# AdaLN block with linear attention and top-2 experts on one core: batch 0's output matrix a step later, and unit 0's transposes, router and gates in another order

## What was changed

On batch 0 the output matrix's product, scaling and both halves of its split are each done one step later, and the masks are spread over two steps; batch 1's are likewise shifted in the second part. Unit 0's transposes go into bank 1, within the last attention step; its square, its high and its low part follow there. Unit 14's state is made before V of unit 15, and unit 15's state after the first expert matmuls of unit 0. Four of 18 filling matmuls go, and batch 1's key sum is taken before unit 1's router. VectorE copies that sum after the gating of unit 0, and takes unit 1's statistics after unit 0's first gate steps. GpSimd and ScalarE take unit 0's hidden parts ahead of other work. The arithmetic is the same.

```diff
--- before.py
+++ after.py
@@ -268,6 +268,10 @@
 
             return any(u.nth(j) for j in range(UPB + 1, UPB + 4))
 
+        def norm_bank(u):
+
+            return bank[1] if u.nth(0) else bank[0]
+
         def place_e(u):
 
             return 0 if u.h else 2
@@ -526,18 +530,23 @@
                                  ALU.subtract).then_inc(e_gTr, 1)
 
             def step_e(u):
+                if u.nth(0):
+                    lo_e(u, 0)
                 if u.plus(1):
                     exp_gates(u.plus(1))
+                if u.nth(0):
+                    lo_e(u, 1)
                 if u.nth(-1):
+                    rstd_e(unit(1))
                     make_prod(u.plus(4))
                 if u.plus(4):
                     make_qz(u.plus(4))
-                if u:
+                if u and not u.nth(0):
                     lo_e(u, 0)
                 if u.plus(1):
                     lo_gates(u.plus(1))
                     wait_alone(pool, met_g, e_gTr, u.count(1, 2))
-                if u:
+                if u and not u.nth(0):
                     lo_e(u, 1)
                 if u.plus(2):
                     norm_e(u.plus(2))
@@ -564,7 +573,6 @@
             pipeline(gp, step_a, 3, 4, UPB)
             norm_e(u0)
             make_qz(unit(2))
-            rstd_e(unit(1))
             add_ksum(unit(NU - 1))
             pipeline(gp, step_e, -1, 6, NU - 6)
 
@@ -647,7 +655,7 @@
                 if u.nth(0):
 
                     act.wait_ge(modrow_read, 2)
-                if u.nth(6):
+                if u.nth(7):
 
                     act.wait_ge(f_ready, B)
                 wait(act, e_h, u.count(1, 0))
@@ -656,6 +664,15 @@
                                          bias=neg_mr[:, 2 + u.h, t:t + 1], scale=rstd[:, 2 + u.h, t:t + 1])
                 last.then_inc(e_xn, 1)
 
+            def hi_e(u):
+
+                wait(act, e_tp, u.count(1, 1))
+                if u.nth(1):
+                    act.wait_ge(a_v, NU - 1)
+                wait(act, e_f1, u.count(NP, -NP))
+                ac.activation(tr_hi[:, place_e(u), :, :].rearrange("p c n -> p (c n)"), norm_bank(u)[:, :], ACT.Copy)\
+                  .then_inc(e_hi, 1)
+
             def square(u):
 
                 wait(act, e_h, u.count(1, 1))
@@ -665,7 +682,7 @@
                                   accum_out=h_n2[:, u.h, t:t + 1]).then_inc(e_sq, 1)
 
             def step_a(u):
-                if u.nth(UPB + 3):
+                if u.nth(UPB + 4):
                     hi_m(0, bank[1])
                 negative_part(u, 0)
                 if u.plus(1):
@@ -673,6 +690,9 @@
                 if u.plus(1) and cast_late(u.plus(1)):
                     cast_activations(u.plus(1))
                 exp_qk(u, 0)
+                if u.nth(NU - 1):
+                    square(unit(0))
+                    hi_e(unit(0))
                 negative_part(u, 1)
                 exp_qk(u, 1)
                 if u.nth(UPB + 6):
@@ -683,8 +703,6 @@
                     normalise(u.plus(2))
                 if u.nth(UPB + 4):
                     hi_o(unit(0))
-                if u.nth(NU - 1):
-                    square(unit(0))
                 keep_v(u)
                 if u.plus(1) and weights_late(u.plus(1)):
                     cast_weights(u.plus(1))
...
@@ -747,6 +756,8 @@
                     hi_o(u.plus(3))
                 if u:
                     hi_hid(u, 0)
+                if u.nth(0):
+                    hi_hid(u, 1)
                 if u and not u.nth(0):
                     gelu(u, 1)
                 if u.nth(-1):
@@ -772,11 +783,10 @@
                     hi_e(u.plus(2))
                 if u:
                     hi_hid(u, 3)
-                if u.nth(3):
+                if u.nth(4):
                     hi_m(1, bank[7])
 
             pipeline(ac, step_a, 0, 2, UPB)
-            hi_e(u0)
             pipeline(ac, step_e, -1, 6, NU - 4)
 
         @block.tensor
@@ -848,11 +858,12 @@
                 qk(u, 0)
                 if u.nth(NU - 1):
                     attend(unit(1))
+                    tp_e(unit(0))
                 if u.plus(1) and not u.nth(0):
                     tp_a(u.plus(1))
                 if u.nth(UPB + 1):
                     sum_k(0, bank[0][:, 0:E])
-                if u.nth(UPB + 2):
+                if u.nth(UPB + 3):
                     make_m(0, bank[1])
                 if u.nth(UPB + 4):
                     tp_o(unit(0))
@@ -863,8 +874,10 @@
                     tp_a(u.plus(1))
                 if u.nth(UPB + 5):
                     attend(unit(0))
+                if u.nth(NU - 1):
+                    kv(u.plus(-1))
                 v(u)
-                if u.plus(-1):
+                if u.plus(-1) and not u.nth(NU - 1):
                     kv(u.plus(-1))
 
             u0 = unit(0)
@@ -919,7 +932,7 @@
                 pe.wait_ge(d_wo, 16)
                 pe.wait_ge(f_kvm, b + 1)
                 if b:
-                    pe.wait_ge(e_sq, 12)
+                    pe.wait_ge(e_sq, 14)
                 for c in range(NC):
                     last = te.matmul(to[:, c * E:(c + 1) * E], kv_m[:, c, :], wo_sb[:, c, :], start=True, stop=True)
                 last.then_inc(f_m, 1)
@@ -952,9 +965,9 @@
             def tp_e(u):
 
                 wait(pe, e_h, u.count(1, 1))
-                if u.plus(1):
+                if u.plus(1) and not u.nth(0):
                     wait(pe, o_x1, u.count(1, 2))
-                transposes(nat[:, 1, :, :], bank[0]).then_inc(e_tp, 1)
+                transposes(nat[:, 1, :, :], norm_bank(u)).then_inc(e_tp, 1)
 
             def route(u):
                 h = place_e(u)
@@ -977,6 +990,7 @@
                 if u.nth(0) and p == 0:
 
                     pe.wait_ge(w_ready, NU)
+                    pe.wait_ge(a_fm, 2 * NU - 1)
                 if u.nth(0) and p == NP - 1:
 
                     pe.wait_ge(a_hf, NU)
@@ -1039,6 +1053,7 @@
                     first(u, 0)
                 if u.nth(-1):
                     first(u.plus(1), 0)
+                    kv(unit(NU - 1))
                 if u.plus(3):
                     tp_o(u.plus(3))
                 if u and not early:
@@ -1069,8 +1084,9 @@
                 if u.plus(2):
                     tp_e(u.plus(2))
                 if u.nth(-1):
-                    fill(bank[6], 11)
-                if u.nth(3):
+                    fill(bank[6], 7)
+                    sum_k(1, bank[6][:, 0:E])
+                if u.nth(4):
                     make_m(1, bank[7])
                 if u and not u.nth(0):
                     second(u, 0)
@@ -1078,12 +1094,8 @@
                     second(u, 1)
                 if u.plus(2):
                     route(u.plus(2))
-                if u.nth(-1):
-                    sum_k(1, bank[6][:, 0:E])
 
             pipeline(te, step_a, 2, 4, UPB)
-            tp_e(u0)
-            kv(unit(NU - 1))
             pe.wait_ge(b2_ready, 3)
 
             pe.wait_ge(route_ready, 1)
@@ -1243,23 +1255,22 @@
                 dve.wait_ge(f_ksum, b + 1)
                 ve.tensor_copy(ksum_row[:, b, :], sums).then_inc(f_ksrow, 1)
 
-            def mask_kv(b):
+            def mask_kv(b, c):
 
                 dve.wait_ge(f_ksrow, b + 1)
                 dve.wait_ge(a_acc, UPB * (b + 1) + 1)
 
                 wait(dve, f_m, b)
-                for c in range(NC):
-                    for half in HALVES:
-                        rows = slice(half, half + 64)
-                        last = ve.scalar_tensor_tensor(kv_b[rows, c, :],
-                                                       ksum_row[rows, b, c * P + half:c * P + half + 64],
-                                                       bv_sb[rows, c:c + 1], kv_acc[rows, b, c, :], ALU.mult, ALU.add)
+                for half in HALVES:
+                    rows = slice(half, half + 64)
+                    last = ve.scalar_tensor_tensor(kv_b[rows, c, :],
+                                                   ksum_row[rows, b, c * P + half:c * P + half + 64],
+                                                   bv_sb[rows, c:c + 1], kv_acc[rows, b, c, :], ALU.mult, ALU.add)
                 last.then_inc(f_step, 1)
 
             def place_kv(b):
 
-                dve.wait_ge(f_step, b + 1)
+                dve.wait_ge(f_step, NC * (b + 1))
                 for half in HALVES:
                     rows = slice(half, half + 64)
                     mask = head_mask[rows, half:half + 64].rearrange("p (o n) -> p o n", o=1).to_broadcast([64, NC, 64])
...
@@ -1406,9 +1417,13 @@
                 if u.nth(0):
                     gate(u, 0)
                     gate(u, 1)
+                    keep_ksum(1, bank[6][:, 0:E])
                 if u.plus(1):
                     gates_a(u.plus(1))
-                if u.nth(4):
+                if u.nth(-1):
+                    stats_e(unit(1))
+                    add_kv(unit(NU - 1))
+                if u.nth(5):
                     lo_m(1, bank[7])
                 if u.plus(4) and not u.nth(-1):
```

(25 more changed lines are left out.)

## The computation

```python
# x: (2, 2048, 256); c: (2, 256); 16 heads of 16; 8 experts 256 -> 128 -> 256
mod = (silu(c) @ wmod).reshape(2, 6, 1, 256)
sa, ca, ga, sb, cb, gb = (mod[:, i] for i in range(6))
ga, gb = (sign(g) * max(abs(g), 0.25) for g in (ga, gb))
# attention, linear in the sequence
h = layernorm(x) * (1 + ca) + sa
Q, K, V = h @ Wq.T + bq, h @ Wk.T + bk, h @ Wv.T + bv     # by heads
Q, K = elu(Q) + 1, elu(K) + 1
KV, K_sum = einsum("bshd,bshe->bhde", K, V), K.sum(axis=1)
Z = 1 / (einsum("bshd,bhd->bsh", Q, K_sum) + 1e-6)
x = x + ga * (einsum("bshd,bhde,bsh->bshe", Q, KV, Z) @ Wo.T + bo)
# experts
h = layernorm(x) * (1 + cb) + sb
logits = unit(h) @ unit(centroids).T + h @ w_route.T      # unit: divided by its norm
gates = softmax of the two largest of the 8 logits, else 0
x = x + gb * sum_e gates[e] * (gelu(h @ w1[e] + b1[e]) @ w2[e] + b2[e])
```

## The kernel as it stood

| | |
|---|---|
| time, median of 3 runs | 367.12 us (366.62 to 367.13) |
| the profiled execution's own time | 367.11 us |
| its span | 365.0 us |
| PE, TensorE matmul, busy | 348.8 us (96%) |
| DVE, VectorE, busy | 287.4 us (79%) |
| POOL, GpSimd, busy | 263.0 us (72%) |
| ACT, ScalarE, busy | 234.3 us (64%) |

### Profiler output for the unedited kernel

One profiled execution on the slowest core, in us unless ns is written; L12 is line 12 of the kernel. 1 busy time (PEld: TensorE's weight loads), 2 busy tenths in 40 slices (PEclk: granted clock), 3 DMA queues, 4 the chain that ended last, 5 costly groups with the idle time before them and its releaser, 6 DMA issues.

```text
span 365.0 us, 8829 instructions
## 1 busy us (share of the span) xinstructions
PE 348.8 (96%) x2780; PEld 326.2 (89%) x2780; DVE 287.4 (79%) x820; ACT 234.3 (64%) x516; POOL 263.0 (72%) x374
## 2 busy tenths in 40 slices
PE   7999999989999987899999999999999999999995
PEld 7877888878888876889999999999999999999895
DVE  4778777776757779989989898898898988886754
ACT  4486787887877754658466485684674855855541
POOL 3457999978975757787877988889889877655210
PEclk9999999999999999999999999999999999999999
DMA  7942630000000032142131422422324214224211
GB/s 264 331 158 79 210 90 0 2 1 2 0 2 4 1 118 73 46 145 86 63 110 41 144 88 61 135 79 78 108 55 128 87 58 144 89 59 145 97 50 57
DMA packets 23714, 31.79 MB, mean 87 GB/s; under 512 B 2289, under 2 KB 14205, under 8 KB 23681
## 3 DMA queue, kind: packets, MB, share of 16 engines
q1 hardware_dynamic: 23240, 31.34, 27.7%
q10 hardware_dynamic: 440, 0.04, 0.1%
HBM read 27.04 MB, written 4.34 MB: 86 GB/s over the span
## 4 chain that ended last, share of the span: by engine, by line
PE 58%; DVE 11%; POOL 7%; issue 4%; ACT 3%; DVEq 0%; POOLq 0%; ACTq 0%
PE bank L788 17%; PE bank L789 16%; PE bank L790 16%; PE bank L796 3%; DVE hid_g L1335 2%; PE bank L966 2%; DVE gT_f L1391 1%; PE bank L843 1%; POOL hid_pair L500 1%; PE bank L820 1%; PE bank L1007 1%; POOL rstd L389 1%; ACT hid_pair L739 1%; DVE bank L1313 1%; DVE den L1286 1%
## 5 line engine op out<-in xcount | busy, mean ns | idle before, releaser
L732 ACT ACTIVATE bank<-bank,cols_sb 128x256 f32<-128x256 f32 x128 | 51.4, 439 | 44.5 <-PE bank L790 44.3
L788 PE MATMUL bank<-tr_hi,w_hi 128*128 128x256 f32 x256 | 73.4, 287 | 0.7 <-DVE hid_g L1335 0.7
L789 PE MATMUL bank<-tr_lo,w_hi 128*128 128x256 f32 x256 | 72.3, 282 | 0.0
L790 PE MATMUL bank<-tr_hi,w_lo 128*128 128x256 f32 x256 | 72.1, 282 | 0.0
L788 PE MATMUL bank<-w_hi,hid_pair 128*128 128x256 f32 x252 | 70.6, 280 | 0.1
L790 PE MATMUL bank<-w_hi,hid_pair 128*128 128x256 f32 x252 | 70.4, 279 | 0.0
L789 PE MATMUL bank<-w_lo,hid_pair 128*128 128x256 f32 x252 | 70.4, 279 | 0.0
L500 POOL TENSOR_TENSOR hid_pair<-hid_g,hid_pair 128x512 fp32r<-128x512 f32 x42 | 54.3, 1294 | 7.1 <-ACT hid_pair L739 3.3
L788 PEld LDWEIGHTS bank<-tr_hi,w_hi 128*128 128x128 f32 x256 | 48.8, 191 | 1.0 <-DVE hid_g L1335 0.9
L790 PEld LDWEIGHTS bank<-tr_hi,w_lo 128*128 128x128 f32 x256 | 48.8, 191 | 0.0
L789 PEld LDWEIGHTS bank<-tr_lo,w_hi 128*128 128x128 f32 x256 | 48.8, 191 | 0.0
(11 more groups left out here) (161 smaller groups left out, 934.9 us busy)
## 6 DMA issues: line engine op xcount, KB each, us to landing
g_bc<-g_dram SPq DMA_DIRECT2D x64, 256.0 KB, 3.5
x_sb<-in_x SPq DMA_DIRECT2D x16, 256.0 KB, 3.2
out<-x_sb SPq DMA_DIRECT2D x15, 256.0 KB, 2.3
early<-in_wmod SPq DMA_DIRECT2D x3, 512.0 KB, 6.8
q_sb<-in_w SPq DMA_DIRECT2D x2, 512.0 KB, 6.4
q_sb<-in_w SPq DMA_DIRECT2D x1, 1024.0 KB, 9.4
mod_row<-mod_dram SPq DMA_DIRECT2D x1, 1024.0 KB, 6.2
q_sb<-in_wqkvT SPq DMA_DIRECT2D x2, 384.0 KB, 5.2
```

Of the source, the lines that this page charges most:

```text
L732: last = ac.activation(half, half, ACT.Gelu, bias=b1_sb[:, e:e + 1])
L788: te.matmul(out_ap, l_hi, r_hi, start=start, stop=False, skip_group_check=shared)
L789: te.matmul(out_ap, l_hi, r_lo, start=False, stop=False, skip_group_check=shared)
L790: return te.matmul(out_ap, l_lo, r_hi, start=False, stop=stop, skip_group_check=shared)
```

## Measured

New time over old: 0.9961, so close to no change.

| | before | after |
|---|---|---|
| time, median of 15 runs each | 367.51 us | 365.89 us (365.04 to 366.96) |
| ratio after to before | | 0.9961, 95% interval 0.9949 to 0.9974 |
| the profiled execution's own time | 367.11 us | 365.83 us |
| its span | 365.0 us | 364.0 us |
| TensorE busy | 348.8 us | 347.0 us |

The kernel is 0.39% faster, 1.4 us by the ratio and 1.6 us by the medians. The forecast was 3.6 us, and the time lies above the range of 362.0 to 365.3 us. VectorE has the same 820 instructions and yet is busy 2.8 us longer; that is the trace to follow. In the profiled execution of the kernel after, TensorE's granted clock was 0.65 between 9 and 18.5 us, far ahead of the first changed instruction; at 77.44 us it is only 0.18 us behind the kernel before, so this is not where the gain went.

A forecast was written before the change was run, and what follows sets the result against it. TensorE was taken to bound the kernel, so only removing its waits or an earlier meeting with VectorE wins time. 367.1 - 1.1 (output matrix) - 2.5 (seam) = 363.5 us, 8 times in 10 between 362.0 and 365.3.

The forecast's parts named there:

- the seam between the attention part and the expert part: Where attention meets experts: earlier router, and gating before the key sum, bring the matmuls after the gate 2.5 us forward.
- the first term: Attention part: the product of batch 0's output matrix starts 1.15 us late behind its masks; moving it wins 1.1 us.
- a step later the masks are done long before: Attention part: one step later, batch 0's product no longer waits for its masks, so 1.1 us is taken off.
- the lead of the seam reaches the end: Expert part: few TensorE waits remain, so the 2.5 us won at the seam should last to the kernel's end.
- the router: At the seam: with unit 0's transposes inside the last attention step, the router can start about 1.6 us earlier.
- the transposes behind the attention add: Expert part: the transposes at 130.84 us wait for VectorE's add at 130.06, and come some 1.3 us earlier.
- the matmuls behind the first gate: Expert part: the matmuls at 135.07 us, which wait 0.68 us for unit 0's gating, come 2.5 us earlier in all.
- The risk named for the other side: ScalarE's square and cast and GpSimd's hidden remainders, moved ahead, delay VectorE by more than the seam wins: 368.2 us.

## Afterwards

### Why the prediction was right about the seam and wrong about the output matrices

The forecast was 363.5 us, a gain of 3.6 us made of 1.1 us from batch 0's output matrix and 2.5 us from the seam between the attention part and the expert part. The measured gain is 1.4 us by the ratio of 0.9961 (medians 365.89 and 367.51 us). The direction came out right, but only because the seam won more than the matrices lost: the sign of the first term was wrong.

**The main cause.** Moving the output matrices was forecast to win 1.1 us and costs 0.8 us: with that part alone in the kernel before, it took 368.33 us against 367.58 us (ratio 1.0022, 1.0009 to 1.0035). The new order at the seam alone took 365.13 us, a gain of 2.4 us. Each output matrix starts with six small VectorE instructions, four masks and two that place the masked state. They read two tensors from SBUF, and such an instruction is held while GpSimd runs a large one that also reads SBUF. Spread over two steps, they meet GpSimd's sums and products in both. The six of batch 0 took 4.47 us instead of 2.57 us. With one operand of each in PSUM, all else as changed, they took 1.71 us beside the same GpSimd work, and the kernel took 364.73 us, a gain of 3.1 us.

**The step that failed first: "a step later the masks are done long before".** The last two masks come behind the feature maps of the next step, and the two placing instructions there took 2.01 us instead of 0.59 us. They ended at 87.63 us, and TensorE's product waited 0.89 us for them, against 1.15 us before. In the kernel before GpSimd is idle beside the placing, and nothing in the forecast asked what it does in the new place. The forecast also took the 1.15 us off without a term for the next wait behind it. With the product gone from the step, TensorE comes to unit 11's matmuls 2.0 us earlier. GpSimd's low part for them ends only 1.0 us earlier (84.52 against 85.54 us), so TensorE waited another 0.54 us. In GpSimd's program this low part stands behind small instructions that wait for statistics, and VectorE takes these behind the first masks, which were held until 80.20 us; with the operands in PSUM this wait is gone as well. So 1.15 us of waits became 1.43 us; the distance of two fixed points around them grew from 14.08 to 14.40 us, and fell to 12.70 us with the operands in PSUM.

**The step that failed second: the lead of the seam reaches the end.** It was argued from few TensorE waits in the expert part. But the masks of batch 1 are spread as well, in the steps of units 2 and 3, and the forecast gave them no term. VectorE's time for them and their placing rose from 2.67 to 3.65 us: one mask in each of the two steps took 1.2 us instead of 0.28 us beside GpSimd's 1.3 us product. TensorE's lead over the kernel before fell from 1.80 us at unit 2 to 1.01 us at unit 11. With that product put behind four small GpSimd instructions in these two steps, the masks were not held, the lead grew from 1.39 to 1.96 us, and the kernel gained 2.6 us over the kernel before instead of 1.4 us. With batch 1's matrix put back instead, it gained 1.9 us.

**What held.** The seam was sized at 2.5 us and measured 2.4 us alone (interval of the ratio 0.9916 to 0.9954, 1.7 to 3.1 us); its trace shows 2.1 us. Its steps came near the forecast: the router 1.28 us earlier (1.6 forecast), the transposes behind the attention add 1.06 us (1.3 forecast), and the matmuls behind the first gate 2.39 us (2.5 forecast). The risk named for the other side, GpSimd's hidden remainders ahead of the gate exponentials, did show: VectorE waited 0.42 us for the exponential at 137.33 us, and TensorE's wait for the next attention add grew from 0.42 to 1.35 us, so that its lead was down to 1.81 us there. That the seam's total came so close to its forecast in spite of this is in part luck. The order of the hidden remainders was not tried apart.

**What stays open.** With batch 1's matrix put back, 0.26 us of the lead still went, most of it at one place near 230 us where the trace names no wait. The two remedies together, operands in PSUM for batch 0 and GpSimd's product moved for batch 1, were not run.

The Trainium skill, "SBUF — State Buffer", section "Who interferes with whom", has the rule: "A DVE instruction with two SBUF inputs contends with a GpSimd instruction that reads SBUF", because the second input comes through a read interface that the two share; the lock is exclusive, and the order of issue decides who is blocked. The traces agree: a placing instruction took 1.28 us beside GpSimd's 1.27 us product, and the pair of them took 0.59 us with one operand in PSUM.

### What to carry to other kernels

Before moving a VectorE instruction, look at where its tensors lie and at what GpSimd does in the new place: here one with two SBUF operands inherited the rest of GpSimd's large instruction (0.28 us became up to 1.28 us). Cutting such a group in two can double the number of encounters. One operand in PSUM, or a swap in GpSimd's order, freed it here without touching the work. And before a wait is taken off in full, look for the wait behind it.

### What the runs showed of the hardware

The hold shows as duration of the VectorE instruction, not as idle time, so no list of waits names it: 64x64 masks with a duration of 0.28 us when free took 1.18 to 1.26 us in the expert part. GpSimd's products are hardly slowed in these encounters (1.27 to 1.32 us, against 1.28 us with VectorE's masks out of the way); one of its two key sums, beside the held masks of batch 0, took 0.84 us instead of 0.74 us. Small GpSimd instructions of two elements do not hold visibly: beside them the masks at 172.84 us took 0.57 us for two. VectorE's masks and placing with one operand in PSUM were not held by any of the GpSimd instructions shown.
